# Rounding in the down-projection's quantizing loop: one fused add pair becomes three adds, one of them from a pointer

## The chip, the cores and the metric

One Trainium2 chip, all eight cores, each with the same program and its own data. The metric is the device time of the slowest core, in microseconds (us). The engines are named as in the profile: PE is TensorE, DVE is VectorE, ACT is ScalarE, POOL is GpSimd, SP is SyncE, which issues most DMAs.

## What is computed

One transformer layer on x of shape (4, 4096, 1024): layer norm, an attention with 16 heads of 64, a residual add, layer norm, and a feed-forward with quantized weights and activations, added to the residual. The change touches the second activation quantization of the feed-forward, the one on `gate * up`:

```python
def _act_quant(x):
    scale = 127.0 / jnp.clip(jnp.max(jnp.abs(x), axis=-1, keepdims=True), 1e-05)
    return jnp.clip(jnp.round(x * scale), -128.0, 127.0) / scale
def _bitlinear(x, w):
    return jnp.einsum('bsi,oi->bso', _act_quant(x), _weight_quant(w))
gate = jax.nn.silu(_bitlinear(x, w_gate))
up = _bitlinear(x, w_up)
return _bitlinear(gate * up, w_down)
```

## The kernel before

Core c takes batch c//2 and one half of its 4096 tokens as queries. The program is written engine by engine, in blocks of `@blk.vector`, `@blk.tensor` and so on; each engine runs its own instructions in the order in which they are written, and waits on semaphores that other engines raise. There is no scheduler and no pool: the order is the order of the code.

Three stages follow each other. To about 600 us the three weight matrices of the feed-forward are read twice (sum of absolute values in L202, then ternary values in L268 to L272) and written back to HBM as bf16. To about 5950 us the keys and values are built and attention runs, four blocks of 512 queries for each of eight head pairs. The rest is the feed-forward, a loop over eight chunks of 256 tokens (`fc`), which the change is in. One chunk goes like this:

- layer norm of 2 x 128 tokens, quantized to integers (L1003 to L1080), transposed to `f_xqf`;
- gate and up: for each of 32 blocks `oc` of 128 hidden units, 8 + 8 matmuls on PE (L1185, L1190), DVE multiplies the gate by its scale (L1205), ACT takes silu (L1228), DVE multiplies by up (L1210) and follows the maximum (L1213, L1215). The result stays as `f_gu`, 32 x 256 f32 per partition;
- the maxima become one scale per token, spread to `f_sb` (L1242 to L1319);
- the quantizing loop, L1322 to L1336: 32 rounds of DVE alone, one per `oc`. A round multiplies a block of `f_gu` by `f_sb` into `f_gr` (L1327), then makes two roundings of `f_gr` by adding and subtracting a large constant: `f_si` with `M23` (L1330), `f_fb` with `M52` (L1331). L1333 makes `f_guq = f_si * h_t + f_fb`. The `v.drain()` calls between them make the next instruction wait until the one before has written. `h_t` was worked out at the start (L147 to L153) from a test that shows whether the adder rounds its intermediate result to f32: it is 1 if so and 0 if not, so that one of the two roundings counts in either case;
- down: 8 blocks `ec` of 32 matmuls on PE (L1360). The first of them waits for `v_gq` of all 32 rounds. The weights `f_wd` come from SP's queue in DMAs of 1 MB into two buffers: two are issued ahead during gate and up, each of the other six when PE has finished the block two before (`t_dn`);
- DVE copies the results out (L1372), PE transposes them (L1385), DVE adds them to the residual `x_tm` (L1399), POOL stores two tiles.

SBUF tiles are given addresses in the order in which they are allocated, and each takes a multiple of 32 bytes in a partition.

Of the kernel before, what the change touches and what calls it, by code (L numbers as in the profile page):

```python
# [6 lines left out]
F32 = mybir.dt.float32  # L7
BF16 = mybir.dt.bfloat16
ALU = mybir.AluOpType
# [2 lines left out]

M23 = 1.5 * 2.0**23
M52 = 1.5 * 2.0**52

S, E = 4096, 1024
SEQ = 2048
# [43 lines left out]
def build_program(dbg=False, stage='full'):  # L61
# [24 lines left out]
    sb = lambda n, s, d: es.enter_context(nc.sbuf_tensor(n, s, d))  # L86
# [6 lines left out]
    eps_t = sb("eps_t", [128, 1], F32)  # L93
    g_t = sb("g_t", [128, 1], F32)
    h_t = sb("h_t", [128, 1], F32)
    sc_t = sb("sc_t", [128, 8], F32)
    mkrow = sb("mkrow", [1, 32], F32)
    mh_row = sb("mh_row", [1, 512], F32)
# [33 lines left out]
    @blk.sync  # L132
    def _(sy):
        s_dc.inc(sy.dma_start(out=id32[:], in_=id32_h), 16)
        s_dc.inc(sy.dma_start(out=onesb[:], in_=ones_h), 16)
        s_dc.inc(sy.dma_start(out=idbf[:], in_=idbf_h), 16)
        for t in range(16):
            s_dx.inc(sy.dma_start(out=x_tm[:, t * E:(t + 1) * E],
                                  in_=x_full[t * 128:(t + 1) * 128, :]), 16)

    @blk.vector
    def _(v):
        v.memset(eps_t[:], 1e-5)
        v.memset(ones_row[:], 1.0)
        v.memset(sc_t[:, 0:1], 0.75)
        v.drain()
        v.tensor_scalar(sc_t[:, 1:2], sc_t[:, 0:1], M23, -M23, ALU.add, ALU.add)  # L147
        v.drain()
        v.tensor_sub(sc_t[:, 2:3], sc_t[:, 1:2], sc_t[:, 0:1])
        v.drain()  # L150
        v.tensor_scalar(g_t[:], sc_t[:, 2:3], 4.0, -1.0, ALU.mult, ALU.add)
        v.drain()
        s_g.inc(v.tensor_single_scalar(h_t[:], g_t[:], 1.0, ALU.add))  # L153

    with ExitStack() as wes:
        wsb = lambda n, s, d: wes.enter_context(nc.sbuf_tensor(n, s, d))
# [770 lines left out]
    with ExitStack() as fes:  # L927
        fsb = lambda n, s, d: fes.enter_context(nc.sbuf_tensor(n, s, d))
        f_ln = fsb("f_ln", [128, 2 * E], F32)
        f_xq = fsb("f_xq", [128, 2 * E], F32)  # L930
# [4 lines left out]
        f_gu = fsb("f_gu", [128, NOC * FSC], F32)  # L935
# [5 lines left out]
        f_gr = fsb("f_gr", [128, FSC], F32)  # L941
        f_si = fsb("f_si", [128, FSC], F32)
        f_fb = fsb("f_fb", [128, FSC], F32)
# [3 lines left out]
        f_sc = fsb("f_sc", [128, 16], F32)  # L947
        f_st = fsb("f_st", [128, 20], F32)
# [24 lines left out]

        if stage == 'ffndbg':
            for nm, sh, dt in [("dxq", [128, 2048], F32), ("dsc", [128, 16], F32),
                               ("dst", [128, 4], F32), ("dgu", [128, 8192], F32),
                               ("dguq", [128, 8192], BF16), ("dfb", [128, 256], F32),
                               ("dsb", [128, 256], F32), ("ddo", [128, 2048], F32),
                               ("dxqf", [128, 2048], BF16), ("dln", [128, 2048], F32)]:
                dbg_aps[nm] = nc.dram_tensor(nm, sh, dt, kind="ExternalOutput").ap()  # L980

        for fc in range(NFC if stage != 'ffndbg' else 1):
# [59 lines left out]
            def _(v):  # L1042
# [3 lines left out]
                for st2 in range(2):  # L1046
# [27 lines left out]
                    v.tensor_scalar(f_u[:], f_t[:], M23, -M23, ALU.add, ALU.add)  # L1074
                    v.tensor_scalar(f_v[:], f_t[:], M52, -M52, ALU.add, ALU.add)
                    v.drain()
# [244 lines left out]
            @blk.vector  # L1321
            def _(v):  # L1322
                v_sb2.w(v, bvsb + 1)
                for oc in range(NOC):
                    if fc >= 1 and oc == 0:
                        t_dn.w(v, btdn)
                    v.tensor_tensor(f_gr[:], f_gu[:, oc * FSC:(oc + 1) * FSC],  # L1327
                                    f_sb[:], ALU.mult)
                    v.drain()
                    v.tensor_scalar(f_si[:], f_gr[:], M23, -M23, ALU.add, ALU.add)  # L1330
                    v.tensor_scalar(f_fb[:], f_gr[:], M52, -M52, ALU.add, ALU.add)  # L1331
                    v.drain()
                    v_gq.inc(v.scalar_tensor_tensor(  # L1333
                        f_guq[:, oc * FSC:(oc + 1) * FSC], f_si[:], h_t[:, 0:1],
                        f_fb[:], ALU.mult, ALU.add))
                    v.drain()  # L1336
# [74 lines left out]
        if stage == 'ffndbg':  # L1411
            @blk.gpsimd
            def _(gp):
                gp.wait_ge(d_y.h, d_y.n)
                for (nm, buf, w) in [("dxq", f_xq, 2048), ("dsc", f_sc, 16),
                                     ("dst", f_st[:, 16:20], 4), ("dgu", f_gu, 8192),
                                     ("dguq", f_guq, 8192), ("dfb", f_fb, 256),
                                     ("dsb", f_sb, 256), ("ddo", f_do, 2048),
                                     ("dxqf", f_xqf, 2048), ("dln", f_ln, 2048)]:
                    src_ap = buf if not hasattr(buf, "shape") or not hasattr(buf, "ap") else buf  # L1420
                    try:
                        src_ap = buf[:, 0:w]
                    except Exception:
                        src_ap = buf
                    d_y.inc(gp.dma_start(out=dbg_aps[nm], in_=src_ap), 16)
                gp.wait_ge(d_y.h, d_y.n)
# [50 lines left out]
```

## Time and profile before

| | us |
|---|---|
| median of 2 runs | 8610.69 (8610.02 to 8611.35) |
| the profiled execution | 8599.71 |
| its span, core 7, the slowest | 8598.2 |
| fastest core's span in it, core 0 | 8557.1 |

The span runs from the first to the last instruction of a core. The profiled execution is 1.5 us longer than its span and 11.0 us (0.13%) below the median of the runs. Busy times of core 7: PE 4142.4 us (48% of the span), DVE 5135.4 us (60%), ACT 1584.1 us (18%), POOL 65.9 us.

### The profile page before, as it was taken

The page shows a single profiled execution, that of the slowest core. Times are in us where ns is not written, and L with a number is a line of the kernel's source. Part 1 is how long each engine was busy: PE and PEld are TensorE (multiplying, and loading weights), DVE is VectorE, ACT ScalarE, POOL GpSimd, SP SyncE. Part 2 cuts the span into 40 slices and gives each one's busy share as a digit, 9 for nine tenths or more (in the row PEclk, how much of TensorE's full clock was granted, in tenths as well). Part 3 has the DMA queues.
Part 4 walks back from the last instruction along what each step waited for, and adds up shares of the span by engine and source line. Part 5 has one row for each costly group of instructions (what it writes and reads, how often), then busy time and mean ns, then how long its engine had stood idle before and what let it go on. Part 6 is the DMA issues. An engine that isn't in the chain of part 4 may idle for free.

```text
span 8598.2 us, 120489 instructions; the slowest of 8 cores (8557.1 to 8598.2 us)
## 1 busy us (share of the span) xinstructions
PE 4142.4 (48%) x38438; PEld 2602.7 (30%) x38438; DVE 5135.4 (60%) x12365; ACT 1584.1 (18%) x2602; POOL 65.9 (1%) x102
## 2 busy tenths in 40 slices
PE   0016645555454555645545555555454454454444
PEld 0015523223232234532322233222232232232332
DVE  5666667677676776667767767675434434434333
ACT  0000023233232330013323233232000000000000
POOL 0000000000000000000000000000000000000000
PEclk9997779789787896768878778787666666666666
DMA  8641100000000001100000000000343343333333
GB/s 278 230 142 35 31 6 1 4 1 1 4 1 1 1 1 45 35 16 1 1 4 1 4 1 1 1 1 18 71 98 72 76 93 71 82 86 76 83 82 75
DMA packets 835917, 394.30 MB, mean 46 GB/s; under 512 B 803427, under 2 KB 803555, under 8 KB 829156
## 3 DMA queue, kind: packets, MB, share of 16 engines
q1 hardware_dynamic: 827044, 353.00, 16.9%
q0 software_dynamic: 8256, 33.58, 1.0%
q8 instruction: 325, 5.32, 0.3%
q14 instruction: 292, 2.39, 0.1%
HBM read 352.95 MB, written 33.55 MB: 45 GB/s over the span
## 4 chain that ended last, share of the span: by engine, by line
DVE 46%; PE 27%; issue 12%; DMA 7%; DVEq 7%; ACT 1%; SPq 0%; ACTq 0%; POOLq 0%; POOL 0%
DVE w_lo L774 15%; DVE w_hi L772 9%; PE pb_av L457 6%; PE pf_d L1360 3%; PE pf_u L1190 2%; PE pf_g L1185 2%; PE pf_d L1190 2%; PE pf_d L1185 2%; PE pb_s L739 2%; DMA f_wd<-wdq 2%; DVE ln_lo L474 2%; DVE ln_hi L472 2%; PE pb_o L843 1%; PE pb_q L843 1%; DVE f_guq L1333 1%
## 5 line engine op out<-in xcount | busy, mean ns | idle before, releaser
L762 ACT ACTIVATE w<-pb_s,cbias 128x512 f32<-128x512 f32 x2048 | 1295.3, 683 | 1540.1 <-PE pb_s L739 1529.1
L774 DVE TENSOR_TENSOR w_lo<-w,w_hi 128x512 bf16<-128x512 f32 x2048 | 1417.5, 692 | 158.1 <-issue 5.6
L772 DVE CAST w_hi<-w 128x512 bf16<-128x512 f32 x2048 | 875.6, 428 | 569.2 <-issue 351.1
L715 PE MATMUL pb_av<-vA,w_hi 128*128 128x129 bf16 x4096 | 519.3, 227 | 1137.2 <-DVEq L777 1137.0
L715 PEld LDWEIGHTS pb_av<-vA,w_hi 128*128 128x128 bf16 x4096 | 385.3, 101 | 1642.2 <-issue 1642.2
L1360 PE MATMUL pf_d<-f_guq,f_wd 128*128 128x256 bf16 x2048 | 306.8, 326 | 534.8 <-DVE f_guq L1333 435.0
L715 PE MATMUL pb_av<-vB,w_hi 128*128 128x129 bf16 x4096 | 521.6, 227 | 0.0
L739 PE MATMUL pb_s<-q_hi,h_hi 64*128 64x512 bf16 x2048 | 465.0, 414 | 102.5 <-ACT w L762 71.5
L719 PE MATMUL pb_av<-vA,w_lo 128*128 128x65 bf16 x4096 | 494.2, 199 | 0.0
L719 PE MATMUL pb_av<-vB,w_lo 128*128 128x65 bf16 x4096 | 493.8, 199 | 0.0
L739 PE MATMUL pb_s<-q_lo,h_hi 64*128 64x512 bf16 x2048 | 460.3, 409 | 0.0
L739 PE MATMUL pb_s<-q_hi,h_lo 64*128 64x512 bf16 x2048 | 459.1, 409 | 0.0
L1360 PEld LDWEIGHTS pf_d<-f_guq,f_wd 128*128 128x128 bf16 x2048 | 235.6, 116 | 607.6 <-issue 545.2
L715 PEld LDWEIGHTS pb_av<-vB,w_hi 128*128 128x128 bf16 x4096 | 390.0, 102 | 0.0
L719 PEld LDWEIGHTS pb_av<-vB,w_lo 128*128 128x128 bf16 x4096 | 384.2, 101 | 0.0
L719 PEld LDWEIGHTS pb_av<-vA,w_lo 128*128 128x128 bf16 x4096 | 380.4, 100 | 0.0
L1185 PE MATMUL pf_g<-f_xqf,f_wg 128*128 128x256 bf16 x1024 | 203.5, 366 | 276.0 <-DVEq L1218 267.0
L1228 ACT ACTIVATE f_si<-f_gr 128x256 f32<-128x256 f32 x256 | 106.6, 416 | 1228.0 <-DVEq L1218 1227.9
L1185 PE MATMUL pf_d<-f_xqf,f_wg 128*128 128x256 bf16 x1024 | 200.8, 362 | 273.0 <-DVEq L1218 273.0
L457 PE MATMUL pb_av<-ln_hi,pw_hi 128*128 128x128 bf16 x2048 | 216.5, 269 | 239.8 <-DVE h_lo L487 234.2
L1205 DVE TENSOR_TENSOR f_gr<-pf_g,f_fb 128x256 f32<-128x256 f32 x128 | 54.4, 425 | 454.8 <-PE pf_u L1190 454.8
L1205 DVE TENSOR_TENSOR f_gr<-pf_d,f_fb 128x256 f32<-128x256 f32 x128 | 54.4, 425 | 448.4 <-PE pf_d L1190 444.6
(219 smaller groups left out, 6733.2 us busy)
## 6 DMA issues: line engine op xcount, KB each, us to landing
f_wg<-wgq SPq DMA_DIRECT2D x256, 256.0 KB, 3.3
f_wu<-wuq SPq DMA_DIRECT2D x256, 256.0 KB, 3.9
f_wd<-wdq SPq DMA_DIRECT2D x64, 1024.0 KB, 8.1
wraw<-wgT SPq DMA_DIRECT2D x16, 2048.0 KB, 10.0
wraw<-wuT SPq DMA_DIRECT2D x16, 2048.0 KB, 10.1
wraw<-wdT SPq DMA_DIRECT2D x64, 512.0 KB, 4.4
xa<-x_full SPq DMA_DIRECT2D x64, 512.0 KB, 3.5
x_tm<-x_full SPq DMA_DIRECT2D x16, 512.0 KB, 13.0
```

Source lines behind the costliest of these rows:

```text
L457: last = te.matmul(pp[:, 0:128], wop[:, ic * 512 + lc * 128:ic * 512 + (lc + 1) * 128], rop[:, ic * 128:(ic + 1) * 128], start=first, stop ...
L472: v.tensor_copy(ln_hi[:, ib * 128:(ib + 1) * 128], src)
L474: v_ls.inc(v.tensor_tensor(ln_lo[:, ib * 128:(ib + 1) * 128], src, ln_hi[:, ib * 128:(ib + 1) * 128], ALU.subtract))
L715: te.matmul(pav[:, pofs:pofs + 129], w_hi[:, wofs + st * 128:wofs + (st + 1) * 128], vb[:, rc * 132:rc * 132 + 129], start=(rc == 0 and st ...
L719: last = te.matmul(pav[:, pofs:pofs + 65], w_lo[:, wofs + st * 128:wofs + (st + 1) * 128], vb[:, rc * 132:rc * 132 + 65], start=False, sto ...
L739: last = te.matmul(pb_s[hidx][:, 0:512], kop[hidx * 64:hidx * 64 + 64, hofs + rc * 128:hofs + (rc + 1) * 128], qop[hidx * 64:hidx * 64 + 6 ...
L762: a_e.inc(sc.activation(w32[:, slot:slot + 512], pb_s[hidx][:, 0:512], AFT.Exp, bias=cbias[:, hidx:hidx + 1], scale=1.0 / 64))
L772: v.tensor_copy(w_hi[:, slot:slot + 512], w32[:, slot:slot + 512])
L774: v.tensor_tensor(w_lo[:, slot:slot + 512], w32[:, slot:slot + 512], w_hi[:, slot:slot + 512], ALU.subtract)
L1185: te.matmul(pg[:, 0:FSC], f_wg[:, buf + ic * 128:buf + (ic + 1) * 128], f_xqf[:, ic * FSC:(ic + 1) * FSC], start=(ic == 0), stop=(ic == 7))
L1190: last = te.matmul(pu[:, 0:FSC], f_wu[:, buf + ic * 128:buf + (ic + 1) * 128], f_xqf[:, ic * FSC:(ic + 1) * FSC], start=(ic == 0), stop=(i ...
L1360: last = te.matmul(pd[:, 0:FSC], f_wd[:, (ec % 2) * 4096 + ic * 128:(ec % 2) * 4096 + (ic + 1) * 128], f_guq[:, ic * FSC:(ic + 1) * FSC], ...
```

## The change

The second rounding of each round of the quantizing loop is made in another way. Before, one instruction added and subtracted `M52` (1.5 x 2^52), both as constants in the instruction. After it, one instruction adds the constant `M17` (1.5 x 2^17) and then the value of a new tile `c5217`, one number per partition (a pointer operand), and after a drain a new instruction subtracts `M52` from `f_fb` in place. `c5217` holds `M52 - M17`, rounded to f32, and is set once at the start by a memset, a drain and an add. In f32 the result `f_fb` is 0 before and after, since any `f_gr` disappears beside `M52`.

```diff
+M17 = 1.5 * 2.0**17
...
+    c5217 = sb("c5217", [128, 1], F32)
...
-        s_g.inc(v.tensor_single_scalar(h_t[:], g_t[:], 1.0, ALU.add))
+        v.tensor_single_scalar(h_t[:], g_t[:], 1.0, ALU.add)
+        v.memset(c5217[:], M52)
+        v.drain()
+        s_g.inc(v.tensor_single_scalar(c5217[:], c5217[:], -M17, ALU.add))
...
                     v.tensor_scalar(f_si[:], f_gr[:], M23, -M23, ALU.add, ALU.add)
-                    v.tensor_scalar(f_fb[:], f_gr[:], M52, -M52, ALU.add, ALU.add)
+                    v.tensor_scalar(f_fb[:], f_gr[:], M17, c5217[:, 0:1],
+                                    ALU.add, ALU.add)
+                    v.drain()
+                    v.tensor_single_scalar(f_fb[:], f_fb[:], -M52, ALU.add)
                     v.drain()
```

What else the diff holds is in the branch for the stage `ffndbg`, which this program does not build.

DVE's order in the quantizing loop of the last chunk, the copy of the scales and one round, before (`f_gr` is the scaled block, `f_si` and `f_fb` the two roundings, `f_guq` the result):

```order
L1319 COPY f_sb<-pf_b 128x256
...
L1327 TENSOR_TENSOR f_gr<-f_gu,f_sb 128x256
L1330 TENSOR_SCALAR f_si<-f_gr 128x256
L1331 TENSOR_SCALAR f_fb<-f_gr 128x256
L1333 SCALAR_TENSOR_TENSOR f_guq<-f_si,h_t,f_fb 128x256
L1327 TENSOR_TENSOR f_gr<-f_gu,f_sb 128x256
```

The same place after; `c` is the tile `c5217`:

```order
L1324 COPY f_sb<-pf_b 128x256
...
L1332 TENSOR_TENSOR f_gr<-f_gu,f_sb 128x256
L1335 TENSOR_SCALAR f_si<-f_gr 128x256
L1336 TENSOR_SCALAR f_fb<-f_gr,c 128x256
L1339 TENSOR_SCALAR f_fb<-f_fb 128x256
L1341 SCALAR_TENSOR_TENSOR f_guq<-f_si,h_t,f_fb 128x256
L1332 TENSOR_TENSOR f_gr<-f_gu,f_sb 128x256
```

A round has five instructions instead of four, and four drains instead of three; nothing else in it moves. Over the whole program DVE has 12,376 rows instead of 12,118: 256 in the loops and two at the start. PE, ACT, POOL and SP have the same instructions in the same order.

The new tile is allocated behind `h_t`. Everything allocated behind it lies 32 bytes further on in each partition: `f_wd` starts at byte 180,672 instead of 180,640, `wraw` at 90,560 instead of 90,528. `x_tm`, the identity matrices and `h_t` stay where they were.

## Rows read from the trace of the kernel before

**Rows 1.** Span and granted clock of each core, the slowest one's row

```profile
core 7: 8598.2 us, clock 0.759
```

**Rows 2.** The page's span in 40 slices: DVE busy and PE clock, in tenths

```profile
DVE  5666667677676776667767767675434434434333
...
PEclk9997779789787896768878778787666666666666
```

**Rows 3.** Waits, 6000 to 8598 us: total us, times, longest us

```profile
DVE f_gr L1205 <- PE pf_d L1190: 444.6, 126, 4.0
...
PE pf_d L1360 <- DVE f_guq L1333: 435.0, 8, 54.4
...
PE pf_d L1360 <- DMA f_wd<-wdq: 98.5, 24, 5.3
```

**Rows 4.** Timeline, end of the last quantizing loop: start us, us, engine, line

```profile
8522.44 0.42 DVE L1327 TENSOR_TENSOR f_gr<-f_gu,f_sb 128x256 f32<-128x256 f32 x1
8522.94 0.29 DVE L1330 TENSOR_SCALAR f_si<-f_gr 128x256 f32<-128x256 f32 x1
8523.15 0.29 DVE L1331 TENSOR_SCALAR f_fb<-f_gr 128x256 f32<-128x256 f32 x1
8523.51 0.48 DVE L1333 SCALAR_TENSOR_TENSOR f_guq<-f_si,h_t,f_fb 128x256 bf16<-128x256 f32 x1
8524.09 0.43 DVE L1327 TENSOR_TENSOR f_gr<-f_gu,f_sb 128x256 f32<-128x256 f32 x1
...
8525.90 1.44 PE L1360 MATMUL pf_d<-f_guq,f_wd 128*128 128x256 bf16 x6 [54.39 <-DVE f_guq L1333]
```

**Rows 5.** DVE groups by shape: busy us, mean ns of one, idle before them

```profile
L1327 DVE TENSOR_TENSOR f_gr<-f_gu,f_sb 128x256 f32<-128x256 f32 x256 | 108.8, 425 | 27.2 <-issue 3.6 <-DVE f_sb L1319 1.2
...
L1330 DVE TENSOR_SCALAR f_si<-f_gr 128x256 f32<-128x256 f32 x256 | 75.3, 294 | 22.5 <-issue 3.4
...
L1331 DVE TENSOR_SCALAR f_fb<-f_gr 128x256 f32<-128x256 f32 x256 | 73.2, 286 | 0.0
...
L1071 DVE TENSOR_SCALAR f_t<-f_ln,f_sc 128x1024 f32<-128x1024 f32 x16 | 12.1, 753 | 1.2
L1074 DVE TENSOR_SCALAR f_u<-f_t 128x1024 f32<-128x1024 f32 x16 | 11.1, 694 | 1.6 <-issue 0.4
...
L1127 DVE TENSOR_SCALAR f_row<-f_m2r,wbar 1x256 f32<-1x256 f32 x8 | 2.7, 340 | 0.8
...
L1270 DVE TENSOR_SCALAR f_trw<-f_trw 1x256 f32<-1x256 f32 x8 | 2.2, 281 | 0.6
```

**Rows 6.** Timeline, DVE, a pair of pointer instructions with no drain between

```profile
5833.85 0.27 DVE L681 TENSOR_SCALAR crow<-ones_row,csc 1x128 f32<-1x128 f32 x1
5834.05 0.27 DVE L683 TENSOR_SCALAR crow<-ones_row,csc 1x128 f32<-1x128 f32 x1
```

**Rows 7.** Timeline, DVE, first quantizing loop: the two longer gaps

```profile
6187.53 0.42 DVE L1327 TENSOR_TENSOR f_gr<-f_gu,f_sb 128x256 f32<-128x256 f32 x1 [0.44 <-issue]
...
6218.08 0.29 DVE L1330 TENSOR_SCALAR f_si<-f_gr 128x256 f32<-128x256 f32 x1 [0.43 <-issue]
```

**Rows 8.** Windows: two in the gate/up stage, one in the last quantizing loop

```profile
core 7: us, PE busy (x) PEld busy (x) DVE busy (x) ACT busy (x) POOL busy (x), PEclk, DMA share, GB/s
8270.00:8440.00 170.00, 97.97 (x484) 63.02 (x484) 55.31 (x141) 12.94 (x29) 0.00 (x0) 0.62 0.40 87
8307.00:8313.00 6.00, 3.74 (x19) 2.34 (x18) 1.61 (x4) 0.42 (x1) 0.00 (x0) 0.50 0.46 98
8471.00:8526.00 55.00, 0.61 (x3) 0.16 (x3) 45.55 (x130) 0.00 (x0) 0.00 (x0) 0.50 0.00 0
```

**Rows 9.** DMA issues: KB each, median us from issue to landing

```profile
f_wd<-wdq SPq DMA_DIRECT2D x64, 1024.0 KB, 8.1
```

**Rows 10.** DVE groups by shape: sums of the weights, loads they wait for

```profile
L202 DVE TENSOR_REDUCE asum<-wraw 128x1 f32<-128x4096 f32 x16 | 70.7, 4420 | 49.9 <-DMA wraw<-wuT 29.6 <-DMA wraw<-wgT 20.3
...
L202 DVE TENSOR_REDUCE asum<-wraw 128x1 f32<-128x1024 f32 x32 | 39.0, 1220 | 54.4 <-DMA wraw<-wdT 54.4
```

More of the change, by code:

```diff
@@ L975, in build_program @@
             for nm, sh, dt in [("dxq", [128, 2048], F32), ("dsc", [128, 16], F32),
-                               ("dst", [128, 4], F32), ("dgu", [128, 8192], F32),
+                               ("dst", [128, 2], F32), ("dgu", [128, 8192], F32),
                                ("dguq", [128, 8192], BF16), ("dfb", [128, 256], F32),
@@ L1414, in _ @@
                 gp.wait_ge(d_y.h, d_y.n)
-                for (nm, buf, w) in [("dxq", f_xq, 2048), ("dsc", f_sc, 16),
-                                     ("dst", f_st[:, 16:20], 4), ("dgu", f_gu, 8192),
+                for (nm, buf, w) in [("dxq", f_xq, 2048),
+                                     ("dst", f_st[:, 18:20], 2), ("dgu", f_gu, 8192),
                                      ("dguq", f_guq, 8192), ("dfb", f_fb, 256),
```

## The prediction

> **What bounds the kernel now.** The cores come first: core 7, the slowest, has a span of 8598.2 us [rows 1], and the sum below is made on it. Then the 40 slices, to find the stage: the last twelve or so are the feed-forward, where DVE stands at 3 to 5 tenths and the PE clock at 6 [rows 2]. Neither engine is busy all the time there, so they must be taking turns, and an instruction added to one of them counts in full if it is added in that engine's turn.
>
> The waits of the feed-forward say whose turn it is [rows 3]. PE's down-projection waited for `f_guq` of L1333 eight times, 435.0 us in all, 54.4 us the longest: once per chunk PE stands idle for the whole quantizing loop and the steps around it. The same view has DVE's waits for the gate and up matmuls and PE's waits for the `f_wd` loads, which come back in the rivals. The timeline shows the end of a loop [rows 4]: DVE's last round starts at 8524.09, and PE's first matmul of the down-projection at 8525.90, after 54.39 us of idle time. Nothing else runs meanwhile: in a window of 55 us within that loop PE was busy for 0.61 us, ACT and POOL not at all, and the DMA share was 0.00 [rows 8]. So there is no cover. The weights for the first two down blocks are in place long before, and the other six are only asked for once PE has run.
>
> One round takes 1.65 us from start to start (8522.44 to 8524.09) [rows 4]. Its parts, also from start to start: `f_gr` to `f_si` 0.50, `f_si` to `f_fb` 0.21, `f_fb` to `f_guq` 0.36, `f_guq` to the next `f_gr` 0.58. The mean durations are 425, 294 and 286 ns for the first three [rows 5]. Where a drain stands between, the next instruction starts about 75 ns after the end of the last (500 less 425; 360 less 286 gives the same). Without a drain `f_fb` starts some 80 ns before `f_si` has ended.
>
> **The change part by part.** The loops run 8 x 32 = 256 rounds; each gets the same two costs.
>
> The pointer. L1336 reads one of its two scalars from a tile. The trace has such pairs of tensor-scalar instructions with f32 from SBUF to SBUF. On 128 x 1024, L1071 with a pointer takes 753 ns and L1074 with constants 694: 59 more. On a single partition with 256 elements, L1127 with a pointer takes 340 and L1270 with constants 281: again 59 [rows 5]. That the difference is the same for 256 and 1024 elements says that it is paid once per instruction, and that the rate per element stays. So 286 + 59 = 345 ns. The bounds: nothing, if the reading of the pointer hides behind `f_si`, as the start of `f_fb` does; or 139 ns, if the instruction falls to the time of the f32 instruction with two tensors, 425 ns for the same 256 elements (L1327). I take 59, as the nearest rows have it. Does it still start before `f_si` ends? L681 and L683, which both have a pointer and no drain between, start 0.20 us apart at 0.27 us each [rows 6], so they overlap too. If `f_fb` did not, it would be 80 ns more.
>
> The new instruction. L1339 subtracts a constant from 256 f32 in place, after a drain: that is L1330's form with one operation less. I take L1330's 294 ns and the 75 ns of the drain, 0.369 us. L1331's 286 is the lower bound with the row at hand (0.361); the upper is again 425, if work in place were slow, 0.500. L1270 works in place, on `f_trw`, and its 281 ns speak against that. The Trainium skill (VectorE: DVE Perf Modes, The TRN2 errata) gives an instruction from SBUF to SBUF 58 cycles and one per element over the mode's factor, at 0.96 GHz. For 256 elements at a factor of two that is (58 + 128) / 0.96 = 194 ns, an estimate; the trace has 294 and 286 for this very shape, and goes first. By the page's figure the sum would be about 26 us smaller (256 x 0.1).
>
> Together 0.059 + 0.369 = 0.428 us a round, and 256 x 0.428 = 109.6 us.
>
> Longer gaps. Now and then a gap in the loop is about 0.35 us longer than the usual 75 ns, put down to "issue": 0.44 and 0.43 us, at 6187.53 and 6218.08 [rows 7]. They lie 18.5 rounds apart, which is some 130 instructions of DVE at seven a round with the drains. L1327 and L1330 have 3.6 and 3.4 us of such gaps [rows 5], so about 16 in all. They seem to come with the count of instructions; at nine a round there would be 16 x 9 / 7 = 20.6, and 4.6 x 0.35 = 1.6 us more.
>
> The start. A memset, a drain and an add on one column, some 0.3 us, before DVE's first wait for a load: nothing. So is the tile move, in the sum: the same DMAs move the same bytes.
>
> The sum is 109.6 + 1.6 = 111 us. The profiled execution of 8599.7 would become 8711. The median of the runs is 11.0 us above that execution, so I add the same 111 to it: 8610.7 + 111 = **8722 us**, 1.3% slower. A measurement of this kernel can tell about 2% from no change, so this is "within 2%", though the runs' own agreement should show its sign.
>
> **The rivals.**
>
> *The loop costs more than its rows say.* The pointer makes `f_fb` wait for `f_si` (80 ns), or takes the rate per element down (another 80 over the 59), or both. It decides in the first loop's rounds. Prices: 256 x 0.080 = 20 us for either, 41 for both: 8743 to 8763. For it: no row has a pointer instruction directly behind a constant one without a drain. Against it: the 59 ns at both lengths, and the overlap of L681 and L683.
>
> *The loop costs less.* The pointer's 59 ns hide in the overlap: 15 us less, 8707. For it: two instructions do run into each other here. Against it: L683's duration is not shorter than its length asks for. I keep it in the range of the likeliest case.
>
> *PE comes back slower, and the kernel is slower by over 2%.* Its granted clock is 0.50 at the end of the loop, the lower of its two levels (1.2 GHz of 2.4), and 0.62 over most of a gate and up stage [rows 8]. If 14 us more of idle time (32 x 0.43) left the clock at the lower level for all the next stage, each of the 256 waits of DVE for gate and up would grow from its mean of 444.6 / 126 = 3.5 us to the 4.0 of the longest [rows 3], which is what a window with 0.50 has. That is 256 x 0.47 = 120 us, and with 111 a total of 231: 8842, 2.7% slower. It decides from about 0.24 us more per wait, with which the sum passes 172 us. Against it: the idle time is 54 us already, so the clock has fallen all it can before the new part begins, and the stage's mix of levels comes long after.
>
> *The kernel does not get slower, because loads get faster.* Every tile behind `c5217` moves by 32 bytes. If a load's time depends on where in a partition it ends, PE's 98.5 us of waits for `f_wd` [rows 3] and DVE's 49.9 + 54.4 = 104.3 for `wraw` [rows 10] are what could shrink. Gone altogether they give 203 us: 8519, 1.1% faster than before. The loads would have to win back 111 of the 203 us, more than half, to break even. A `f_wd` load takes 8.1 us to land [rows 9], and PE waits some 4 us for it, so this asks for a load at half its time. I find nothing in the trace that speaks for it. It can go the other way too: a tenth on each load, 0.8 us on 24 waits, is 19 us more, 8741.
>
> The Trainium skill (DMA: Bandwidth & Descriptors, How a descriptor splits into AXI transactions) has a rule for this: transactions start at multiples of 256 bytes, and a piece that starts elsewhere pays for the bytes ahead of it. `f_wd` moves from 160 to 192 bytes past such a multiple. By the rule, if it holds for the writing side, a 256-byte piece needs two transactions in both cases and 14 beats of 32 bytes in place of 13, so the load would be a little slower and not faster. No row before the change shows loads at two addresses, so it is open whether the rule bears on it.
>
> **How the numbers follow.** The likeliest, the sum as it stands, gets 0.82. Its own range is 8700 to 8740: from the hidden pointer at 8707, with 7 us for the spread between executions (the two runs differ by 1.3 us, the profiled one by 11), to the same on top, 8733, and half of a small effect of the tile move. A dearer loop gets 0.07, slower loads 0.04, the slower PE 0.04, faster loads 0.03. The range of 8 in 10 takes in the lower end of the dearer loop and the slower loads: 8697 to 8750. Slower by over 2% (above 8783) is the slower PE: 0.04. Faster by over 2% would need more than all the load waits that I count: 0.01. The rest, 0.95, is within 2%.
>
> **What would show it.** In the profile after: L1336 at 345 ns, L1339 at 294 or a little under, a round at 2.08 us (1.65 + 0.43), `f_guq` still 0.48 us. PE's wait for `f_guq` goes from 435.0 to about 546 us over eight, the longest from 54.4 to 68. DVE's busy time grows by about 256 x (0.059 + 0.294) = 90 us. The waits for gate, up and `f_wd` and the two earlier stages stay within a few us. I am wrong on the pointer if L1336 is at 286 or at 425, on the overlap if it starts 0.29 us behind L1335, on the drain if L1341 follows L1339 by other than 0.37, and on the tile move if `f_wd` lands in another time than 8.1 us.

## The result, and the profile after

| | before | after |
|---|---|---|
| median, us | 8610.69 (6 runs) | 8709.16 (7 runs) |
| lowest and highest | 8593.36 to 8621.51 | 8698.69 to 8741.46 |
| profiled execution's slowest span | 8598.2 | 8699.2 |

The ratio is 1.0119, with a 95% interval of 1.0101 to 1.0137: slower by 87 to 118 us, 102 in the middle. The medians lie 98.5 us apart, the two spans 101.0. The forecast was 8722, 111 us more.

The cores' spans first; fastest, slowest and one between:

```profile
core 0: 8691.1 us, clock 0.763
...
core 5: 8675.7 us, clock 0.759
...
core 7: 8699.2 us, clock 0.759
```

Core 7 is the slowest again, and its mean clock is the same as before [rows 1]. Its DVE groups in the quantizing loop come next (busy us and mean ns of one, then the idle time before them):

```profile
L1341 DVE SCALAR_TENSOR_TENSOR f_guq<-f_si,h_t,f_fb 128x256 bf16<-128x256 f32 x256 | 124.2, 485 | 20.3 <-issue 1.3
L1332 DVE TENSOR_TENSOR f_gr<-f_gu,f_sb 128x256 f32<-128x256 f32 x256 | 108.8, 425 | 24.6 <-DVE f_sb L1324 1.2 <-issue 0.4
...
L1336 DVE TENSOR_SCALAR f_fb<-f_gr,c 128x256 f32<-128x256 f32 x256 | 88.9, 347 | 0.2
...
L1339 DVE TENSOR_SCALAR f_fb<-f_fb 128x256 f32<-128x256 f32 x256 | 75.4, 294 | 20.4 <-issue 0.9
L1335 DVE TENSOR_SCALAR f_si<-f_gr 128x256 f32<-128x256 f32 x256 | 75.3, 294 | 20.7 <-issue 1.3
```

These answer to L1327, L1330 and L1331 in [rows 5]. `f_gr` and `f_si` are as they were, 425 and 294 ns. `f_fb` with its pointer takes 347 ns in place of 286, and the new instruction L1339 takes 294. The idle time before L1336 is still near nothing, 0.2 us, so it still runs into the instruction ahead of it. (VectorE's rows on this core number 12,365 before and 12,623 after by the two pages: the difference of 258 is as stated ahead of the prediction, but the totals stated there, 12,118 and 12,376, are not those of the pages.) The end of the last loop in the timeline, which answers to [rows 4]:

```profile
8625.65 0.43 DVE L1332 TENSOR_TENSOR f_gr<-f_gu,f_sb 128x256 f32<-128x256 f32 x1
8626.16 0.29 DVE L1335 TENSOR_SCALAR f_si<-f_gr 128x256 f32<-128x256 f32 x1
8626.36 0.35 DVE L1336 TENSOR_SCALAR f_fb<-f_gr,c 128x256 f32<-128x256 f32 x1
8626.79 0.29 DVE L1339 TENSOR_SCALAR f_fb<-f_fb 128x256 f32<-128x256 f32 x1
8627.16 0.49 DVE L1341 SCALAR_TENSOR_TENSOR f_guq<-f_si,h_t,f_fb 128x256 bf16<-128x256 f32 x1
...
8627.90 1.44 PE L1368 MATMUL pf_d<-f_guq,f_wd 128*128 128x256 bf16 x6 [68.20 <-DVE f_guq L1341]
```

From start to start: 0.51, 0.20, 0.43, 0.37. The first two are a round's old steps, and the third is the pointer instruction with its drain (347 + 75 = 422). The fourth is the new instruction with its drain (294 + 75 = 369). In the waits of the feed-forward, as in [rows 3]:

```profile
PE pf_d L1368 <- DVE f_guq L1341: 543.8, 8, 68.6
...
DVE f_gr L1210 <- PE pf_d L1195: 447.1, 128, 4.3
...
PE pf_d L1368 <- DMA f_wd<-wdq: 98.9, 25, 5.4
```

PE waited 543.8 us for `f_guq` in place of 435.0: 108.8 more, which is more than the whole difference of the spans. The waits for gate and up rose by 2.5 us over the group shown, and those for `f_wd` by 0.4 on this core; on the mean of the eight cores they rose from 96.5 to 102.1 us.

To see every stage and not one core, I took from the DVE timeline of each of the eight cores the times at which each of the eight chunks enters and leaves a stage, and their mean over the 64 chunks (the last column has 56, as the last chunk has none behind it). In an ordinary table, us per chunk, with the kernels of the experiments below beside them:

| | first to last `f_gr` of gate/up | from there to the first `f_guq` | first to last `f_guq` | last `f_guq` to last `f_do` | to the next chunk's first `f_gr` |
|---|---|---|---|---|---|
| before | 166.09 | 16.14 | 51.86 | 50.39 | 41.89 |
| after | 166.04 | 16.62 | 65.01 | 49.90 | 41.91 |
| e1_tile | 166.28 | 16.15 | 51.86 | 50.50 | 42.00 |
| e2_pointer | 165.99 | 16.20 | 53.04 | 49.77 | 41.94 |
| e3_instruction | 166.00 | 16.64 | 63.10 | 49.45 | 41.93 |
| e4_no_drain | 165.96 | 16.46 | 57.70 | 49.94 | 42.03 |
| e7_shift | 166.19 | 16.13 | 51.19 | 50.62 | 41.94 |
| e5_one_rounding | 166.18 | 15.68 | 27.76 | 50.41 | 41.98 |
| e6_wait_by_block | 165.82 | 16.14 | 51.84 | 43.12 | 41.96 |
| e8_both | 165.70 | 15.67 | 27.77 | 42.87 | 41.98 |

The change is in two columns: 65.01 - 51.86 = 13.15 us for 31 rounds, and 0.48 for the first one. Times eight that is 109.0 us. The down stage gave back 0.49 x 8 = 3.9. The first `f_gr` of the feed-forward starts at 5992.3 us before and at 5989.2 after, on the mean of the cores: another 3.1. So 102 of the 109 us remain, which is the measured middle. The 3.1 are not shown to come from the change: in the ten kernels of this document, one profiled execution each, that start lies anywhere from 5988.2 to 5995.7 us.

### The profile page after: what moved, and what is told of

Its sections match the earlier page's. It is cut to its first block, busy times and chain, and to the rows that moved or that the text cites. A ratio compares the mean times of both kernels' runs of the same rounds, so it can differ in the third digit from the quotient of the medians.

```text
span 8699.2 us, 121004 instructions; the slowest of 8 cores (8675.7 to 8699.2 us)
## 1 busy us (share of the span) xinstructions
PE 4132.2 (48%) x38438; PEld 2597.4 (30%) x38438; DVE 5226.7 (60%) x12623; ACT 1586.2 (18%) x2602; POOL 61.3 (1%) x102
## 4 chain that ended last, share of the span: by engine, by line
DVE 46%; PE 26%; issue 12%; DMA 7%; DVEq 7%; ACT 1%; SPq 0%; ACTq 0%; POOLq 0%; POOL 0%
DVE w_lo L779 15%; DVE w_hi L777 9%; PE pb_av L462 6%; PE pf_u L1195 2%; PE pf_d L1368 2%; PE pf_g L1190 2%; PE pf_d L1195 2%; PE pf_d L1190 2%; DMA f_wd<-wdq 2%; PE pb_s L744 2%; DVE ln_lo L479 2%; DVE ln_hi L477 2%; PE pb_q L848 1%; DVE f_guq L1341 1%; PE pb_o L848 1%
## 5 line engine op out<-in xcount | busy, mean ns | idle before, releaser
L1368 PE MATMUL pf_d<-f_guq,f_wd 128*128 128x256 bf16 x2048 | 292.5, 316 | 642.7 <-DVE f_guq L1341 543.8
```

What stands on the lines that cost most here:

```text
L1368: last = te.matmul(pd[:, 0:FSC], f_wd[:, (ec % 2) * 4096 + ic * 128:(ec % 2) * 4096 + (ic + 1) * 128], f_guq[:, ic * FSC:(ic + 1) * FSC], ...
```

## The experiments

All are edits of the kernel before, and each was timed beside it on the same chip: e1 to e4 on one chip (the kernel before 8599.97 us), e5 to e8 on another (8595.55). Where waits or gaps are given as a mean, it is over the eight cores.

**e1_tile: the tile alone.**

```diff
     h_t = sb("h_t", [128, 1], F32)
+    c5217 = sb("c5217", [128, 1], F32)
```

> The kernel before with the tile c5217 allocated behind h_t and never used: every tile behind it lies 32 bytes further on, no instruction is added. My theory (the address costs nothing): the time of the kernel before within 0.2%, f_wd 8.1 us to land, PE's waits for f_wd near 98 us. Rival (loads pay for where they end): f_wd lands in another time, by a tenth or more (0.8 us), and the time moves by up to 19 us up, or down where the loads got faster.

Measured: 8599.03 us beside 8599.97, ratio 0.9999 (0.9991 to 1.0008). The load:

```profile
f_wd<-wdq SPq DMA_DIRECT2D x64, 1024.0 KB, 7.9
```

The changed kernel, with the same addresses, has this:

```profile
f_wd<-wdq SPq DMA_DIRECT2D x64, 1024.0 KB, 8.3
```

7.9 and 8.3 us at the same address, 8.1 at the old one [rows 9]: the spread between two executions is wider than anything that the 32 bytes do, and neither is a tenth away. PE's waits for `f_wd` are 100.5 us on the mean, 96.5 before; e3, whose tiles have not moved, has 99.9. My theory holds. The rule of the Trainium skill (DMA: Bandwidth & Descriptors, How a descriptor splits into AXI transactions), by which, if it holds for the writing side, a piece would have needed 14 beats for 13, shows no such effect here: the time is the same to 0.1%.

**e2_pointer: the pointer alone.** The tile is filled with `-M52` at the start, by one memset.

```diff
-                    v.tensor_scalar(f_fb[:], f_gr[:], M52, -M52, ALU.add, ALU.add)
+                    v.tensor_scalar(f_fb[:], f_gr[:], M52, c5217[:, 0:1],
+                                    ALU.add, ALU.add)
```

> The kernel before with one scalar of f_fb (-M52) read from the tile, no instruction added in the loop. My theory: the instruction takes 345 to 348 ns in place of 286, starts 0.21 us behind f_si as before, a round is 1.71 us, PE's waits for f_guq go from 435 to 450 us (256 x 0.060 = 15), the time rises by 15 us (0.2%). Rival (the pointer is dear only in company of the added instruction, or hides here): round at 1.65, waits at 435. Rival (a pointer behind a constant form is held until f_si has ended): round at 1.79, waits at 471.

Two rounds of the first loop on its slowest core, DVE's timeline:

```profile
6189.81 0.29 DVE L1332 TENSOR_SCALAR f_si<-f_gr 128x256 f32<-128x256 f32 x1
6190.02 0.35 DVE L1333 TENSOR_SCALAR f_fb<-f_gr,c 128x256 f32<-128x256 f32 x1
6190.44 0.48 DVE L1336 SCALAR_TENSOR_TENSOR f_guq<-f_si,h_t,f_fb 128x256 bf16<-128x256 f32 x1
6191.02 0.42 DVE L1329 TENSOR_TENSOR f_gr<-f_gu,f_sb 128x256 f32<-128x256 f32 x1
6191.52 0.29 DVE L1332 TENSOR_SCALAR f_si<-f_gr 128x256 f32<-128x256 f32 x1
```

The second row starts 0.21 us behind the first and takes 0.35 us, and the round is 6191.52 - 6189.81 = 1.71 us. The rivals on the round (1.65, 1.79) have fallen. But the waits did not rise by 15:

```profile
PE pf_d L1363 <- DVE f_guq L1336: 445.1, 8, 55.7
```

They rose to 445 us, by 10. The other 5 are the longer gaps of [rows 7]: on the mean the loops of this kernel have 0.6 us of them where the kernel before has 7.0, 16 gaps of which each is 0.35 us above the usual. The down stage took 0.62 us less a chunk, another 5. The 5 us that are left are too few to be seen in the times: the ratio is 0.9999 (0.9990 to 1.0008, so at most 7 us), where I had expected 1.0017. On the time my theory missed; the part of it that was on the instruction held.

**e3_instruction: the instruction and its drain alone.** It adds 0.0, which leaves `f_fb` as it is.

```diff
                     v.drain()
+                    v.tensor_single_scalar(f_fb[:], f_fb[:], 0.0, ALU.add)
+                    v.drain()
```

> The kernel before with a third instruction in place on f_fb (adding the constant 0.0) and its drain, no pointer and no tile. My theory: 294 ns and 75 ns for the drain, a round is 2.02 us, PE's waits for f_guq 435 + 94 = 529 us, the time rises by 94 us or, if the down stage gives some back as in the changed kernel, by 80 to 94. Rival (the drain in the middle is what costs and the instruction is nearly free): waits under 480.

```profile
6190.01 0.29 DVE L1330 TENSOR_SCALAR f_si<-f_gr 128x256 f32<-128x256 f32 x1
6190.22 0.28 DVE L1331 TENSOR_SCALAR f_fb<-f_gr 128x256 f32<-128x256 f32 x1
6190.58 0.29 DVE L1333 TENSOR_SCALAR f_fb<-f_fb 128x256 f32<-128x256 f32 x1
6190.95 0.48 DVE L1335 SCALAR_TENSOR_TENSOR f_guq<-f_si,h_t,f_fb 128x256 bf16<-128x256 f32 x1
6191.53 0.42 DVE L1327 TENSOR_TENSOR f_gr<-f_gu,f_sb 128x256 f32<-128x256 f32 x1
6192.03 0.29 DVE L1330 TENSOR_SCALAR f_si<-f_gr 128x256 f32<-128x256 f32 x1
```

The third row is the new one: 0.29 us, and 0.37 from its start to the next. A round is 2.02 us, and the waits for `f_guq` are 527.9 on the mean, 92.8 more. The ratio is 1.0090 (1.0076 to 1.0104), 65 to 89 us on 8600. My theory holds on the instruction and on the waits. The time is at the lower edge of my 80 to 94 us, 77 by the ratio and 81 by the medians: 7.5 us came back in the down stage (50.39 to 49.45 a chunk).

The two halves add up. The loops' columns give 1.18 + 0.06 for e2 and 11.24 + 0.50 for e3, 12.98 together, and the changed kernel has 13.63 a chunk. The 0.65 between them is about what the gaps make: of the 7.0 us before, e2 has lost 6.4 and e3 2.4, 8.8 in sum, and the changed kernel only 2.9. The difference is 5.9 us, or 0.7 a chunk.

**e4_no_drain: the same instruction without a drain ahead of it.** It writes the unused `f_mx`, so that nothing needs to wait.

```diff
                     v.tensor_scalar(f_fb[:], f_gr[:], M52, -M52, ALU.add, ALU.add)
+                    v.tensor_scalar(f_mx[:], f_gr[:], M52, -M52, ALU.add, ALU.add)
```

> The kernel before with a third tensor-scalar instruction of constants, from f_gr to the unused tile f_mx, behind f_fb and with no drain before it. My theory (two instructions run into each other by some 80 ns where no drain stands between): it starts 0.21 us behind f_fb, a round is 1.86 us, PE's waits for f_guq rise by 256 x 0.207 = 53 us to 488, the time by about 50 us. Rival (an instruction costs its full duration and the drain nothing): 0.286 to 0.294 us a round, waits 509 or more.

```profile
6190.80 0.29 DVE L1330 TENSOR_SCALAR f_si<-f_gr 128x256 f32<-128x256 f32 x1
6191.00 0.28 DVE L1331 TENSOR_SCALAR f_fb<-f_gr 128x256 f32<-128x256 f32 x1
6191.21 0.28 DVE L1332 TENSOR_SCALAR f_mx<-f_gr 128x256 f32<-128x256 f32 x1
6191.56 0.48 DVE L1334 SCALAR_TENSOR_TENSOR f_guq<-f_si,h_t,f_fb 128x256 bf16<-128x256 f32 x1
...
6192.65 0.29 DVE L1330 TENSOR_SCALAR f_si<-f_gr 128x256 f32<-128x256 f32 x1
```

Each of the three tensor-scalar instructions starts 0.20 or 0.21 us behind the one ahead, though each takes 0.28 or 0.29. The round is 6192.65 - 6190.80 = 1.85 us. The waits are 483.4 us on the mean, 48 more, and the ratio 1.0062 (1.0046 to 1.0078), 40 to 67 us. So a third instruction of this length costs 0.20 us behind an independent one and 0.37 behind a drain (e3). It is not quite the same instruction, as it makes two adds from `f_gr` where e3's makes one in place; their durations are 286 and 294 ns. The rival has fallen.

**e7_shift: one more instruction at the very start.** This is about the gaps, which behaved against my expectation in e2 and in the changed kernel.

```diff
+        v.memset(sc_t[:, 3:4], 0.0)
         s_g.inc(v.tensor_single_scalar(h_t[:], g_t[:], 1.0, ALU.add))
```

> The kernel before with one more DVE instruction at the very start (a memset of an unused column of sc_t), nothing in the loops and no tile moved. In the kernel before, the longer gaps put down to issue stood at the same two instructions of every quantizing loop (16 in all, 7.0 us); in e2_pointer, which also has one instruction more at the start, 0.6 us of them were left on the mean of the cores. My theory (a gap belongs to a place in the stream of instructions, and shows only where DVE has nothing left to do at that place): here too the gaps in the loops go from 7.0 us to under 2, PE's waits for f_guq from 435 to about 430 us, and the time stays within 0.2%, other gaps having moved too. Rival (in e2 the slower round hid them): gaps 7.0 us, waits 435.

```profile
L1328 DVE TENSOR_TENSOR f_gr<-f_gu,f_sb 128x256 f32<-128x256 f32 x256 | 108.8, 425 | 24.4 <-DVE f_sb L1320 1.2
...
L1331 DVE TENSOR_SCALAR f_si<-f_gr 128x256 f32<-128x256 f32 x256 | 75.3, 294 | 20.2 <-issue 0.8
```

Before, the same two groups have 3.6 and 3.4 us put down to "issue" [rows 5]; here `f_gr` has none and `f_si` 0.8 (mean over the cores in all: 0.5 for 7.0). The waits for `f_guq` are 429.7 on the mean, 5.4 less. The ratio is 0.9996 (0.9987 to 1.0005). The rounds are those of the kernel before, so the slower round of e2 is not what hid the gaps, and the rival has fallen. Only the place of the loops in the stream of DVE's instructions was changed. The 5.4 us are not seen in the time: by the table, 1.8 us are more in the down stage and 0.8 in gate and up.

**e5_one_rounding: the loop made shorter.** `f_fb` and the choice by `h_t` are left out of the loop, and the rounding by `M23` is written to `f_guq` at once.

```diff
-                    v.tensor_scalar(f_si[:], f_gr[:], M23, -M23, ALU.add, ALU.add)
-                    v.tensor_scalar(f_fb[:], f_gr[:], M52, -M52, ALU.add, ALU.add)
-                    v.drain()
-                    v_gq.inc(v.scalar_tensor_tensor(
-                        f_guq[:, oc * FSC:(oc + 1) * FSC], f_si[:], h_t[:, 0:1],
-                        f_fb[:], ALU.mult, ALU.add))
+                    v_gq.inc(v.tensor_scalar(
+                        f_guq[:, oc * FSC:(oc + 1) * FSC], f_gr[:], M23, -M23,
+                        ALU.add, ALU.add))
```

> The other way from the change: f_fb and the choice by h_t are left out, and the add and subtract of M23 write f_guq at once. A round has two instructions and two drains. My theory (the loop counts in full): 0.50 for f_gr and 0.37 to 0.39 for the rounding, 0.88 us a round in place of 1.65, PE's waits for f_guq 435 less 197 = 238 us, the time about 8600 less 190 = 8410. Rival (part of it comes back as waits for loads, f_wd of the next chunk or f_wg): PE's waits for DMA rise by more than 20 us and the time stays above 8430.

```profile
6190.54 0.43 DVE L1327 TENSOR_TENSOR f_gr<-f_gu,f_sb 128x256 f32<-128x256 f32 x1
6191.04 0.29 DVE L1330 TENSOR_SCALAR f_guq<-f_gr 128x256 bf16<-128x256 f32 x1
6191.42 0.42 DVE L1327 TENSOR_TENSOR f_gr<-f_gu,f_sb 128x256 f32<-128x256 f32 x1
```

A round is 0.88 us. The waits for `f_guq` are 236.1 us on the mean, 199 less, and the waits for `f_wd` stay at 96.7. Time 8402.13 beside 8595.55, ratio 0.9775 (0.9760 to 0.9790): 181 to 206 us less. My theory holds, and the rival with it falls: nothing took the place of the time removed. The loop counts in full in both directions.

**e6_wait_by_block: PE waits by block.**

```diff
-                v_gq.w(te, bvgq + NOC)
                 for ec in range(NEC):
...
                     for ic in range(NOC):
+                        if ec == 0:
+                            v_gq.w(te, bvgq + ic + 1)
```

> The kernel before, but in the first of the eight down blocks each matmul waits only for its own round of the loop in place of all 32. No instruction is added or removed on DVE. My theory (PE's turn comes after DVE's only because of one wait): the 6 us of the first block vanish behind the loop, the loads behind it start that much earlier, the second block then runs at the lower clock and takes back some: 3.5 to 5.9 us a chunk, 28 to 47 us in all, time about 8560. Rival (the loads of f_wd set the end of the down stage, and start no earlier in effect): PE waits longer for f_wd, by the same amount, and the time stays within 10 us.

Time 8538.73 beside 8595.55, ratio 0.9933 (0.9920 to 0.9947): 46 to 69 us less, about 57, more than the 28 to 47 that I had expected. PE's row at the first loop's end in the kernel before, on core 6, and its rows at the same place in this one:

```profile
6232.70 9.10 PE L1360 MATMUL pf_d<-f_guq,f_wd 128*128 128x256 bf16 x64 [54.31 <-DVE f_guq L1333]
```

```profile
6226.22 6.67 PE L1361 MATMUL pf_d<-f_guq,f_wd 128*128 128x256 bf16 x33 [1.28 <-DVE f_guq L1333]
6234.46 3.65 PE L1361 MATMUL pf_d<-f_guq,f_wd 128*128 128x256 bf16 x32 [1.58 <-DMA f_wd<-wdq]
```

Before, two blocks run together after the loop, for 9.10 us. Here the last matmul of the first block and the whole of the second make the 6.67 us, at the lower clock level, and the block after them starts when its load is there:

```profile
core 6: us, PE busy (x) PEld busy (x) DVE busy (x) ACT busy (x) POOL busy (x), PEclk, DMA share, GB/s
6228.00:6230.00 2.00, 2.00 (x11) 1.35 (x10) 0.00 (x0) 0.00 (x0) 0.00 (x0) 0.50 0.83 192
...
6234.00:6236.00 2.00, 1.54 (x15) 1.41 (x16) 0.00 (x0) 0.00 (x0) 0.00 (x0) 1.00 0.70 163
```

From the starts of `f_do` on DVE, the mean intervals over 64 chunks say where the gain is. From the last `f_guq` to the first `f_do` it was 6.91 us and is 1.11, so 5.80 less. To the second it was 3.49 and is 5.69, 2.20 more, as expected from the lower level. That is 3.6 us, the lower end of my range. The six blocks after these took 9.65 + 3.66, 9.76 + 3.62, 9.62 + 3.67, or 39.98 us (39.99 unrounded); they now take 5.81 + 5.59, 6.15 + 6.16, 6.17 + 6.44, or 36.32. Those 3.7 us a chunk, 29 in all, are the half of the gain that I had not expected. Before, the loads were asked for in pairs, 3.5 us apart and then 9.7, as the blocks ended; now they are asked for some 6 us apart all through.

The waits are only a small part of it. Over the six blocks and the 64 chunks PE was at work for 27.90 us and idle for 12.08 before, and is at work for 24.98 and idle for 11.33 now: 2.9 of the 3.7 us are matmuls that take less time, and 0.75 is less waiting. The mean granted clock over the six blocks is 0.80 before and 0.90 now. The six blocks of the sixth chunk on core 7, before and then in e6, are close to these means (columns as above; the clock is the third figure from the end):

```profile
7880.56:7920.76 40.20, 27.27 (x192) 21.58 (x192) 2.55 (x6) 0.00 (x0) 0.00 (x0) 0.83 0.94 180
```

```profile
7818.43:7854.69 36.26, 25.09 (x192) 20.16 (x192) 2.55 (x6) 0.00 (x0) 0.00 (x0) 0.91 0.94 178
```

Before, PE waits 3.8 to 4.0 us ahead of the first block of each pair, and over that wait and block the mean clock is 0.72 or 0.73, over the second block 0.99 or 1.00. In e6 it waits 1.7 to 2.1 us ahead of every block, and the mean over each is 0.90 to 0.97. So the even spacing pays mainly through the clock. That it is the shorter idle stretches that keep the clock up, I infer from these figures; no run moved the loads alone.

**e8_both: e5 and e6 together.**

> e5_one_rounding and e6_wait_by_block together. My theory: a round of 0.88 us still leaves PE time for one matmul of some 0.2 us, so both gains add up: 8600 less 190 less 28 to 47, about 8370. Rival (the gains overlap because the first block now ends late): not below 8400.

8349.83 beside 8595.55, ratio 0.9715 (0.9702 to 0.9728): 246 us less, where e5 and e6 have 193 and 57 apart, 250 in sum. The gains add up, and my 8370 was 20 us too high because I had put e6 too low. This is the version that beats both kernels. It leaves out only the second rounding, which is 0 in f32, and the choice by `h_t`. By the two ratios to the kernel before (0.9715 and 1.0119) it is 4.0% below the changed kernel; the two were not timed side by side.

## Why the prediction was right, point by point

*Where the turn is.* Right. The loop had no cover: 109.0 us were added in it and 102 of them are in the time. e5 shows the same with the other sign, e6 that it is one wait of PE that puts the loop on the path. The signs that I had named are there too: the waits for `f_guq` came to 543.8 us with 68.6 the longest (546 and 68 forecast), and DVE's busy time on the profiled core grew by 91 us, from 5135.4 to 5226.7 (90 forecast).

*The pointer.* Right in size: 59 ns forecast, 61 in the changed kernel (347 less 286), 60 in e2. The bounds of nothing and 139 were not needed. The overlap with `f_si` stayed, as L681 and L683 had it; the rival of the dearer loop has fallen by the start-to-start times in both kernels.

*The new instruction.* Right: 294 ns and 75 for the drain, 0.369 us forecast, 0.37 measured, with a pointer ahead of it or without (e3). The estimate of 194 ns by the formula of the Trainium skill (VectorE: DVE Perf Modes, The TRN2 errata) is 92 and 100 ns short of the rows of this shape, 286 and 294 ns, before and after. The same section says that the formula falls short of a single instruction's duration, and that the fixed part measured there was about 150 cycles; with that the estimate is (150 + 128) / 0.96 = 290 ns, and the trace agrees. I had passed over that sentence.

*The longer gaps.* Wrong, though small. I had them grow with the count of instructions, from 16 to 20.6, 1.6 us more. In the changed kernel's last loop they stand here,

```profile
8576.48 0.29 DVE L1339 TENSOR_SCALAR f_fb<-f_fb 128x256 f32<-128x256 f32 x1 [0.43 <-issue]
...
8606.34 0.48 DVE L1341 SCALAR_TENSOR_TENSOR f_guq<-f_si,h_t,f_fb 128x256 bf16<-128x256 f32 x1 [0.43 <-issue]
```

29.86 us apart, which is 14 rounds of nine rows and two rows more: 128. Before, from an `f_gr` to an `f_si` 18 rounds on, it is 18 x 7 + 2 = 128 too. Counted over all of DVE's rows of the trace, drains and semaphore rows with them, the place comes up every 128 rows exactly, in every loop of all ten kernels. Where it falls on a computing instruction behind a drain, the gap is 0.42 to 0.46 us, every time. Where it falls on a drain, or on an instruction that runs into the one ahead, the next gap is 0 to 0.29 us. So the gaps depend on where the loop stands in the count.

In the kernel before, a chunk has 775 rows, which is 6 x 128 + 7, and 7 rows are just one round: the place meets the same two instructions in each of the eight loops, all 16 times uncovered. One row more at the start (e7, e2) puts all 16 on drains. In the changed kernel a chunk has 839 rows, the place wanders through the round, and only 8 of its 18 times in the loops are uncovered; its loops have 4.1 us of such gaps on the mean, not 9. What failed is the step from the distance to the number. That the kernel before had every gap uncovered is chance, and I had taken its 16 for the rule.

*The sum.* 109.6 + 1.6 = 111.2 forecast for the loop, 109.0 measured. Of the 9 us between my 111 and the 102 of the ratio, 2 lie in the loop. The other 7 lie in the step from the loop to the median: I carried the whole sum over, and 3.9 us came back in the down stage, for which I had no term, and 3.1 before the feed-forward, which no run ties to the change. The remaining 4 of the 13 us between 8722 and 8709.16 are the spread of the medians: 102 us by the ratio, 98.5 by the two medians. The lower end of my range allowed 7 us for the spread and the upper one 11 (8733), without a reason for the difference. The result lies 9 us above the lower end, and 15 of the 22 us of room there were for a hidden pointer, which did not happen.

*The rivals.* The dearer and the cheaper loop fell by the rows. The slower PE did not come: the gate and up stage is 166.04 us a chunk where it was 166.09. The rows of PE's next work after the longer idle time, in the last chunk:

```profile
core 7: us, PE busy (x) PEld busy (x) DVE busy (x) ACT busy (x) POOL busy (x), PEclk, DMA share, GB/s
8627.90:8630.00 2.10, 2.10 (x11) 1.44 (x12) 0.00 (x0) 0.00 (x0) 0.00 (x0) 0.50 0.04 8
8630.00:8632.00 2.00, 2.00 (x14) 1.53 (x13) 0.00 (x0) 0.00 (x0) 0.00 (x0) 0.68 0.00 0
8632.00:8634.00 2.00, 2.00 (x20) 1.80 (x19) 0.42 (x1) 0.00 (x0) 0.00 (x0) 1.00 0.00 0
```

The clock starts at the lower level, at which the loop of the kernel before ended too [rows 8], and is at the upper one after 4 us. The faster or slower loads fell by e1. By the letter of my sign, `f_wd` did land in another time, 8.3 us for 8.1; as e1 has 7.9 at the same address, the sign was drawn too finely.

*What stays open.* The down stage is a little shorter in each of the four kernels with a longer loop, 49.45 to 49.94 us, than in the four with the old or a shorter one and PE's wait in place, 50.39 to 50.62. By the intervals between the `f_do`, the changed kernel is faster in the first block (6.72 us for 6.91) and in the third (9.12 for 9.65). It is not the loads: over the last six blocks PE is idle for 12.80 us a chunk in it and was for 12.08, and in all four kernels with a longer loop it is idle for no less than before. PE's own work got shorter, from 27.90 to 26.89 us, at a mean granted clock of 0.83 for 0.80. The down matmuls of core 7, before and after, say the same:

```profile
L1360 PE MATMUL pf_d<-f_guq,f_wd 128*128 128x256 bf16 x2048 | 306.8, 326 | 534.8 <-DVE f_guq L1333 435.0 <-DMA f_wd<-wdq 98.5 <-DVE f_do L1372 1.3
```

```profile
L1368 PE MATMUL pf_d<-f_guq,f_wd 128*128 128x256 bf16 x2048 | 292.5, 316 | 642.7 <-DVE f_guq L1341 543.8 <-DMA f_wd<-wdq 98.9
```

Why the clock is at its upper level for a larger part of the stage there is not shown, and the sizes do not follow the length of the loop.

## What to carry to other kernels

An instruction costs what it adds from start to start at its place. An added 256-element instruction of some 0.29 us cost 0.37 us behind a drain (e3) and 0.20 us beside an independent neighbour (e4), and one scalar read from a tile in place of a constant 0.06 us. Where one engine works alone while the other waits for all of its work, each such step counts in full, times its rounds; read the wait that ends the turn (435 us here) before anything else, and ask whether the waiting engine could start on the first piece. Differences under some 10 us in 8600 are not to be read from the times, but they can be read from the sum of one wait over all cores.

## What I had not expected of the hardware

- One memset at the start of the program took 5.4 us out of loops 6 ms later: DVE's gaps put down to "issue" fell from 7.0 to 0.5 us (e7). Such a gap comes up every 128 rows of DVE's stream, costs about 0.35 us on a computing instruction behind a drain, and is wholly or mostly covered elsewhere in the round.
- Spreading the first blocks of the down stage changed the rhythm of the six behind them, from 39.98 us to 36.32 (e6), though they have the same matmuls and loads; 2.9 of the 3.7 us are the matmuls themselves, at a mean granted clock of 0.90 for 0.80.
- The tile move of 32 bytes under every large tile changed nothing that eleven runs could show (ratio 0.9999, 0.9991 to 1.0008).
